# Turning the normalised rows of a dense stage: TensorE transposes in fp32 or DMA transposes in 2-byte types

### What does this kernel compute?

```python
def fake_quant(x, scale, zp):
    return (clip(round(x / scale + zp), 0, 255) - zp) * scale

x = layernorm(x + y @ w_proj.T)                       # "proj"
x = layernorm(x + fake_quant(x) @ fake_quant(ctx))    # "quant"
base   = x @ W_base.T + b_base                        # "ffn"
z      = einsum('bth,erh->bter', x, A)                # 16 experts, rank 8
alpha  = softmax(log(prior + EPS) + x @ router_W.T + router_b)
x = layernorm(x + base + sum_e alpha_e * 2 * (z_e @ Bm_e.T))
```

### Which lines change?

TensorE no longer turns the rows of proj and quant items. For a proj item ACT applies scale and zero point to the fp32 rows (tokens on partitions), DVE clips and rounds them to bf16 right after the LayerNorm's rows, and a DMA transpose from SyncE's queue writes qaT. For a quant item ACT writes the high fp16 rows, DVE the low ones at the start of the next item (in an ffn item after the router), and two DMA transposes write xT. The rows of ffn items are turned as before. The buffers affine and q_rows lie over xoT and xo; x_rows is new. The load of w_q1 stands behind all the transposes in SyncE's program.

```diff
-        MID, END = {2: 0, 4: 2, 6: 4, 8: 6, 10: 8, 11: 10}, {2: 1, 4: 3, 6: 5, 8: 7, 10: 9}
+        MID = {8: 6, 10: 8, 11: 10}
...
-        affine, clip = sb("affine", [P, 2, HALF], F32), sb("clip", [P, 2, HALF], F32)
+        affine = m.xoT[:, :, :].rearrange("p k t -> p (k t)")
+        q_rows = m.xo[:, :].bitcast(BF16).rearrange("p (n c) -> p n c", n=2)
+        x_rows = sb("x_rows", [P, 2, 2, C], F16)
...
@@ sync
+                for layer, t in SEQ:
+                    at = slice(t * P, (t + 1) * P)
+                    if layer == "proj":
+                        sp.wait_ge(rounded, t + 1)
+                        sp.dma_start(qaT[:, :, at], q_rows[:, t % 2, :], transpose=True).then_inc(qa_in[t], 16)
+                    if layer == "quant":
+                        for z, done in ((0, rows_hi), (1, rows_lo)):
+                            sp.wait_ge(done, t + 1)
+                            sp.dma_start(m.xT[:, t, :, z, :], x_rows[:, t % 2, z, :], transpose=True).then_inc(xs_in[t], 16)
                 sp.wait_ge(mm_ready, 2 * AT["proj", TT - 1] + 2)
                 sp.dma_start(m.s1[:, :, :], d["w_q1"]).then_inc(next_in, 16)
@@ tensor
-                    if layer != "proj":
-                        before = AT["proj" if layer == "quant" else "quant", t]
-                        pe.wait_ge(t_lo, 2 * before + 2)
                     if layer == "quant":
+                        pe.wait_ge(qa_in[t], 16)
...
                     if layer == "ffn":
+                        pe.wait_ge(xs_in[t], 32)
...
-                    if n in END:
-                        turn(END[n])
@@ scalar
+                def rows_affine(n):
+                    t = SEQ[n][1]
+                    act.wait_ge(ln.normed, n + 1)
+                    wait(act, rounded, t)
+                    act.activation(affine, ln.rows[:, n % 2, :], ACT.Identity, bias=m.q1_zp[:, 0:1], scale=m.q1_inv[:, 0:1])\
+                        .then_inc(affined, 1)
+                    act.activation(m.x[:, t, :], ln.rows[:, n % 2, :], ACT.Copy).then_inc(saved, 1)
+
+                def rows_split(n):
+                    t = SEQ[n][1]
+                    act.wait_ge(ln.normed, n + 1)
+                    if t >= 2:
+                        act.wait_ge(xs_in[t - 2], 32)
+                    act.activation(x_rows[:, t % 2, 0, :], ln.rows[:, n % 2, :], ACT.Copy).then_inc(rows_hi, 1)
+                    act.activation(m.x[:, t, :], ln.rows[:, n % 2, :], ACT.Copy).then_inc(saved, 1)
@@ vector
+                def rows_rounded(t):
+                    dve.wait_ge(affined, t + 1)
+                    dve.tensor_scalar(affine, affine, 0.0, 255.0, ALU.max, ALU.min).then_inc(clipped, 1)
+                    if t >= 2:
+                        dve.wait_ge(qa_in[t - 2], 16)
+                    dve.wait_ge(clipped, t + 1)
+                    dve.tensor_scalar(q_rows[:, t % 2, :], affine, MAGIC, MAGIC + 128.0, ALU.add, ALU.subtract).then_inc(rounded, 1)
+
+                def rows_low(n):
+                    t = SEQ[n][1]
+                    dve.wait_ge(rows_hi, t + 1)
+                    if t >= 2:
+                        dve.wait_ge(xs_in[t - 2], 32)
+                    dve.tensor_tensor(x_rows[:, t % 2, 1, :], ln.rows[:, n % 2, :], x_rows[:, t % 2, 0, :], ALU.subtract).then_inc(rows_lo, 1)
...
                     if n in MID:
                         rows_turned(MID[n])
+                    if n and SEQ[n - 1][0] == "quant":
+                        rows_low(n - 1)
                     if layer == "ffn":
                         router_lo(t)
...
-                    if n in END:
-                        rows_turned(END[n])
...
                     ln.dve_rows(dve, n, free)
+                    if layer == "proj":
+                        rows_rounded(t)
```

More of the change, by code:

```diff
@@ L858, in stage_dense @@
         z_ready, z_turned, z_hi, z_lo = sem("z_ready"), sem("z_turned"), sem("z_hi"), sem("z_lo")
-        turned, t_hi, clipped, t_lo = sem("turned"), sem("t_hi"), sem("clipped"), sem("t_lo")
+        turned, t_lo = sem("turned"), sem("t_lo")
+        affined, clipped, rounded, rows_hi, rows_lo = (sem(n) for n in ("affined", "clipped", "rounded", "rows_hi", "rows_lo"))
+        qa_in, xs_in = ([sem(f"{n}{t}") for t in range(TT)] for n in ("qa_in", "xs_in"))
         saved, biased, owned = sem("saved"), sem("biased"), sem("owned")
@@ L870, in stage_dense @@
         CONSTS_AT = 2
-        def splits_before(n):
-            return sum(layer != "ffn" for layer, _ in SEQ[:n])
         with nc.Block() as block:
@@ L906, in turn @@
                 def turn(n):
+                    t = SEQ[n][1]
                     pe.wait_ge(ln.normed, n + 1)
                     for h in range(2):
-                        wait(pe, t_lo, 2 * n - 1 + h)
+                        wait(pe, t_lo, 2 * t - 1 + h)
                         for k in range(4):
@@ L963, in keys_values @@
                 def keys_values(t):
-                    pe.wait_ge(t_lo, 2 * AT["ffn", t] + 2)
+                    pe.wait_ge(t_lo, 2 * t + 2)
                     wait(pe, kvt_done, t - 1)
@@ L986, in rows_turned @@
                 def rows_turned(n):
-                    layer, t = SEQ[n]
+                    t = SEQ[n][1]
                     act.wait_ge(ln.normed, n + 1)
[L989 to L993, removed]
+                    act.activation(m.x[:, t, :], ln.rows[:, n % 2, :], ACT.Copy, scale=sel[:, ORDER[t]:ORDER[t] + 1]).then_inc(saved, 1)
@@ L994, in rows_turned @@
                     for h in range(2):
[L995 to L1005, removed]
+                        act.wait_ge(turned, 2 * t + h + 1)
@@ new lines, in rows_turned @@
+                        act.activation(m.x3T[:, t, 4 * h:4 * h + 4, :], tr[h][:, :].rearrange("p (k t) -> p k t", k=4), ACT.Copy).then_inc(t_lo, 1)
+                def rows_affine(n):
[5 more added lines that the diff above has]
+                    act.activation(m.x[:, t, :], ln.rows[:, n % 2, :], ACT.Copy).then_inc(saved, 1)
@@ L1016, in _ @@
                         rows_turned(MID[n])
+                    if n and SEQ[n - 1][0] == "quant":
+                        rows_split(n - 1)
                     if layer == "ffn":
@@ L1025, in _ @@
                         act.activation(prior[:, :], prior[:, :], ACT.Ln).then_inc(ln_done, 1)
-                    if n in END:
-                        rows_turned(END[n])
+                    if layer == "proj":
+                        rows_affine(n)
                 keys_values(0)
@@ L1081, in rows_turned @@
                 def rows_turned(n):
-                    layer, t = SEQ[n]
+                    t = SEQ[n][1]
                     for h in range(2):
[L1084 to L1101, removed]
-                        else:
-                            split_lo(dve, m.xT[:, t, 4 * h:4 * h + 4, 1, :], tr[h][:, :].rearrange("p (k t) -> p k t", k=4), 1.0,
-                                     m.xT[:, t, 4 * h:4 * h + 4, 0, :]).then_inc(t_lo, 1)
@@ new lines, in rows_turned @@
+                        dve.wait_ge(t_lo, 2 * t + h + 1)
+                        wait(dve, own_turned, 2 * (t - 1) + h + 1)
+                        own, new = m.xoT[:, 4 * h:4 * h + 4, :], m.x3T[:, t, 4 * h:4 * h + 4, :]
+                        if t == 0:
+                            dve.tensor_scalar(own, new, sel[:, ORDER[0]:ORDER[0] + 1], None, ALU.mult).then_inc(own_turned, 1)
+                        else:
+                            dve.scalar_tensor_tensor(out=own, in0=new, scalar=sel[:, ORDER[t]:ORDER[t] + 1], in1=own,
+                                                     op0=ALU.mult, op1=ALU.add).then_inc(own_turned, 1)
@@ L1146, in _ @@
                                                      op0=ALU.mult, op1=ALU.add).then_inc(q_sum, 1)
-                    free = ((turned, 2 * (n - 1)), (saved, n - 1))
+                    free = ((saved, n - 1),) + (((turned, 2 * (SEQ[n - 2][1] + 1)),) if n >= 2 and SEQ[n - 2][0] == "ffn" else ())
                     for h in range(2):
@@ L1168, in rows_saved @@
                     if layer == "ffn" and t:
+                        if t == 1:
+                            pool.wait_ge(qa_in[TT - 1], 16)
                         wait(pool, owned, t - 1)
```

### Where does the old version spend its time?

The page is one execution under the profiler, slowest core; times in us unless marked ns, Lnnn a source line. Parts: engine busy times, 40 slices in busy tenths (PEclk is TensorE's granted clock), DMA queues, the critical chain, the costliest instruction groups (busy, mean ns, idle before and its releaser), DMA issues. The chain is left out here.

```text
span 594.0 us, 13157 instructions; the slowest of 8 cores (578.1 to 594.0 us)
## 1 busy us (share of the span) xinstructions
PE 517.2 (87%) x4798; PEld 314.7 (53%) x4798; DVE 442.8 (75%) x1124; ACT 339.7 (57%) x814; POOL 245.0 (41%) x320
## 2 busy tenths in 40 slices
PE   3878789999999999987988999989969896998972
PEld 1443545555555556543544555555856674894430
DVE  2657959898989897968757888786358796775665
ACT  3558769797979797767515321331249893666120
POOL 0473857778787875220000022123337750405200
PEclk9997979999999999997999999999998899789978
DMA  8866999998988967976914160000399903359300
GB/s 207 257 157 133 167 171 150 198 168 178 176 173 170 203 123 150 219 124 126 189 46 151 34 250 1 2 1 0 133 361 255 314 4 132 154 213 212 73 0 35
DMA packets 101552, 86.29 MB, mean 145 GB/s; under 512 B 90096, under 2 KB 91504, under 8 KB 99952
## 3 DMA queue, kind: packets, MB, share of 16 engines
q1 hardware_dynamic: 98832, 72.47, 52.3%
q0 software_dynamic: 2464, 12.85, 8.9%
q10 hardware_dynamic: 192, 0.13, 0.1%
HBM read 66.29 MB, written 0.52 MB: 112 GB/s over the span
## 5 line engine op out<-in xcount | busy, mean ns | idle before, releaser
L318 PE MATMUL bank<-wb_h,xT 128*128 128x384 f16 x512 | 151.3, 341 | 12.5 <-DVE wb_l L76 10.6
L531 ACT ACTIVATE a_probs<-bank,a_nmax 128x128 f16<-128x128 f32 (+3 forms) x128 | 68.5, 535 | 33.6 <-DVE a_nmax L573 27.8
L318 PE MATMUL bank<-wb_l,xT 128*128 128x384 f16 x256 | 87.2, 341 | 0.0
L573 DVE CUSTOM_DVE_ANT_0 bank<-bank,a_bias 128x128 f32<-128x128 f32 (+3 forms) x128 | 60.5, 511 | 23.5 <-PE bank L361 20.0
L318 PEld LDWEIGHTS bank<-wb_h,xT 128*128 128x128 f16 x512 | 51.4, 100 | 48.9 <-DVE wb_l L76 12.7
L532 ACT ACTIVATE bank<-bank,a_nmax 128x128 f32<-128x128 f32 (+3 forms) x128 | 65.4, 511 | 0.0
L76 DVE SCALAR_TENSOR_TENSOR a_probs<-bank,a_probs 128x128 f16<-128x128 f32 (+3 forms) x128 | 61.0, 481 | 0.5 <-ACT bank L532 0.4
L731 POOL TENSOR_TENSOR a_t<-a_qk,a_cos 128x256 f32<-128x256 f32 x32 | 25.5, 798 | 73.7 <-ACT a_qk L487 53.1
L293 PE MATMUL bank<-a_v_h,a_probsT 128*128 128x32 f16 x320 | 38.3, 180 | 9.3 <-DVE yT_l L76 5.2
L293 PEld LDWEIGHTS bank<-a_v_h,a_probsT 128*128 128x128 f16 x320 | 27.4, 97 | 30.5 <-issue 14.7
L816 POOL TENSOR_TENSOR de_rstd<-de_ve,de_half 128x1 f32<-128x1 f32 x12 | 6.6, 549 | 84.2 <-DVE de_ve L797 84.2
(11 more groups left out here) (319 smaller groups left out, 1496.3 us busy)
## 6 DMA issues: line engine op xcount, KB each, us to landing
x<-in_w_attn POOLq DMA_DIRECT2D x24, 384.0 KB, 4.7
s<-in_w_q SPq DMA_DIRECT2D x1, 4096.0 KB, 14.1
l_s<-in_w_xq SPq DMA_DIRECT2D x4, 1024.0 KB, 10.3
l_s<-in_w_o SPq DMA_DIRECT2D x1, 4096.0 KB, 20.9
s<-in_w_xk SPq DMA_DIRECT2D x1, 4096.0 KB, 25.8
l_s<-in_ctxT SPq DMA_DIRECT2D x1, 4096.0 KB, 13.4
x<-in_w_attn SPq DMA_DIRECT2D x8, 384.0 KB, 8.7
l_s<-in_ctx_rows SPq DMA_DIRECT2D x1, 3072.0 KB, 9.8
```

The lines of the kernel that those rows point to most:

```text
L318: mm = pe.matmul(LIN[i % 2][:, 0:QKV], m.xT[:, i, k, int(p == 2), :], (w_l if p == 1 else w_h)[:, lg % 2, k, :], start=(n == 0), stop=(n = ...
L531: act.activation(probs[:, u % RING, 0:n], SC[u % 4][:, 0:n], ACT.Exp, bias=shift, scale=-1.0).then_inc(exp_hi, 1)
L573: dve.tensor_tensor_reduce(SC[u % 4][:, 0:n], SC[u % 4][:, 0:n], bias[:, T - n:T], -1.0, BIG, ALU.add, ALU.min, nmax[:, u % RING:u % RING ...
```

### How fast was the old version?

| what | before |
|---|---|
| three runs, median (range) | 597.91 us (596.41 to 598.52) |
| profiled execution, its span on the slowest core | 594.0 us |
| spans of the eight cores | 578.1 to 594.0 us |
| granted TensorE clock, mean of the slowest core | 0.953 |
| whole span, busy: PE / DVE / ACT / POOL | 517.2 / 442.8 / 339.7 / 245.0 us |
| 296 to 424 us, busy: PE / DVE / ACT / POOL | 119.86 / 94.38 / 37.25 / 24.03 of 128 us |
| granted clock from 296 to 424 us | 1.00 in every 4 us |
| transposing DMA of the attention stage (a_probsT, 200 to 260 us), issue to landing, median | 3.5 us |
| w_q1 load (4096 KB) in the dense stage, issue to landing | 14.1 us |

### What did the forecast say?

It took VectorE to set the pace up to the first ffn item, though TensorE is busier over the whole dense stage. 3.5 us later at zT_l, less 2 late, gave about 1.4 us slower: 599.3 us, range 594.5 to 603.0.

### Did it help?

The kernel now needs 1.6% more time.

The changed kernel took 608.28 us in the median where the kernel before took 598.21 us in the same session; the ratio is 1.0163, with a 95% interval of [1.0109, 1.0218]. The ratio compares fast runs alone, and two of the six runs behind the 608.28 us, of 608.67 and 641.93 us, were slow ones. In a second session the change took 599.86 us against 595.03 us, ratio 1.0098 [1.0062, 1.0134]. So it is slower by 1.0 to 1.6%.

The account below looks back on a forecast made before the run.

Parts of the forecast that it names:

- Up to the first ffn item VectorE sets the pace, so the six transposed items ahead of it return nothing.: Dense stage before zT_l: VectorE decides the pace, so six of the eight removed turns return nearly nothing.
- Four waits for the affine pass, 1.25 us each.: After each proj item's rows VectorE waits for ScalarE's affine pass, 1.25 us with handover, 5.0 us in all.
- 1.2 us of them vanish in the wait for constants.: Some 1.2 us of the first two affine waits vanish in VectorE's existing 2.0 us wait for constants.
- The last proj item's clip and round move ahead of the router, 1.7 us.: Before zT_l on VectorE: four halves of 0.43 us, or 1.7 us, move ahead of the router.
- A 2.0 us collision with GpSimd may vanish.: VectorE's normalised rows, 2.83 us beside a GpSimd addition, may lose a 2.0 us collision as the order shifts.
- Together 3.5 us later at zT_l.: Sum of the terms put before VectorE up to zT_l: 5.0 + 1.7 - 1.2 - 2.0 = 3.5 us later.
- Late in the stage the change wins 2 us: 1 us for the two turns that stood in z's latency, 1 us for looser order.: Late dense stage: 1 us won for the last two removed turns, 1 us for looser order.
- The DMA transposes hide.: The new DMA transposes, 3.5 us to landing for the attention's, should hide and cost nothing.
- The later weight load hides: The weight load of 14.1 us, now issued later, should hide.

### Why was the prediction right in direction and too small in size?

The dense stage runs twelve items, and an ffn item needs a small value z (its low half is zT_l), which VectorE makes out of TensorE's first products and TensorE multiplies at the item's end. "Early" is here the part up to the first zT_l, "late" the part from there to the stage's last product.

The kernel became slower by 1.6% (1.0% in a second session) because the 8.5 us of transposes that TensorE no longer does were not what the stage waited for, while the new route lengthened what it did wait for. Early, VectorE now stands four times for ScalarE's affine pass, 1.31 us each, and the first zT_l comes 53.3 to 53.9 us after the stage's first sums on every core, where the mean was 50.6 us. Late, the operand turned by DMA comes 1.4 us after TensorE is ready for it, which makes the late part 64.0 instead of 62.9 us; and on the four cores (three in the second session) where TensorE's granted clock also falls to its lower level behind the longer waits, it is 67.8 to 68.1 us. TensorE's idle time in the stage rose from 8.0 to 16.3 us. The stage grew by 6.0 us in the mean of the cores (113.4 to 119.4): 2.9 us early and 3.1 us late, of which 1.1 us is on every core and 2.0 us is the low clock's share (4.0 us on four of eight).

- *Up to the first ffn item VectorE sets the pace, so the six transposed items ahead of it return nothing.* Right for the outcome. With the 64 removed transposes put back as dead work the first zT_l stayed at 53.6 us after the stage's first sums, and the kernel was not slower (ratio to before 1.0056, the change 1.0163 and 1.0098). But in the kernel before it held on four cores only, 47.6 to 49.7 us; on the four where TensorE's clock had fallen early, zT_l came at 51.9 to 54.0 us, and after the change those cores were between 0.5 us sooner and 1.5 us later.
- *Four waits for the affine pass, 1.25 us each.* Right: four of 1.31 us.
- *1.2 us of them vanish in the wait for constants.* Right on the core it was read from, where that wait fell from 2.00 to 0.58 us. Three other cores had no such wait, and there the first zT_l came 5.7 to 6.2 us later.
- *The last proj item's clip and round move ahead of the router, 1.7 us.* They move, but not ahead of anything that counts: before, they already stood between the router and zT_l (one of the four passes begins at 355.60 us, zT_l at 356.73 us). From the router's start to zT_l it was 3.96 us and is 2.83 us. VectorE's whole work up to zT_l grew by 0.5 us on that core, 40.16 to 40.65 us: each clip and round takes 0.3 us less in whole rows, and the low rows of a second quant item now stand ahead of zT_l.
- *A 2.0 us collision with GpSimd may vanish.* Wrong: four rows of 2.8 us are found on each core before and after. The Trainium skill's SBUF — State Buffer (Who interferes with whom) says that VectorE and GpSimd share a port pair as an exclusive lock held for a whole instruction; the 2.83 us where others take 0.81 agree.
- *Together 3.5 us later at zT_l.* On the core of the rows it was 53.3 - 49.7 = 3.6 us, by luck: waits grew by 3.1 us where the terms had 3.8, work by 0.5 us where they had 1.7, and the 2.0 us that were to be gained did not come. On the other cores it was between 0.5 us sooner and 6.2 us later.
- *Late in the stage the change wins 2 us: 1 us for the two turns that stood in z's latency, 1 us for looser order.* This is the step that failed. The late part went from 62.9 to 66.0 us in the mean, a loss of 3.1 us, and nothing is won on any core: 1.1 us are lost where the clock stays up, 4.9 to 5.2 us where it falls. The turn in z's latency was free already (2.68 us from z's transpose to its products with it, 2.47 us without), since zT_l waits for VectorE, which had been given the low rows (1.21 us) ahead of it; and xT then came 1.4 us late by DMA (0.8 to 1.4 us where the clock was low), so that the stretch from the third to the fourth zT_l went from 15.0 to 16.6 us. With the quant rows turned by TensorE again it is 15.0 us. The forecast had no term for the clock.
- *The DMA transposes hide.* Wrong in part: TensorE waits for the turned rows 5 to 9 us in all on cores 0 and 6. Most land in 3.0 to 3.6 us, but the first one of the stage, beside the loads of the constants, in 6.0 to 9.5 us. *The later weight load hides*: right, it landed before the stage's end and no wait for it shows.

The metric takes the slowest core, so it asks which cores the low clock strikes and not the mean: in both profiles the three slowest cores are among those where it fell late. Of the clock the Trainium skill's TensorE: Matmul & The Clock Gate (What's actually happening) says that "the default state is throttled, and activity releases the throttle", between 1.2 and 2.4 GHz. The traces agree: on core 6 the granted clock went from 1.00 to 0.50 behind a wait of 2.20 us for z, before the wait for xT began, and the same order holds on all seven cores of the two profiles where it fell there. Not all of the lost clock cost time. Of the 5.5 us lost in the stage (1.3 before), 3.0 lie ahead of the first zT_l, and there cores that lost 1.7 us and cores that lost 5.1 us reach zT_l within 0.6 us of each other.

What the single parts show: with only the proj rows quantised this way the kernel lost 0.75%, with only the quant rows nothing that can be measured (0.9987 [0.9956, 1.0019]); the two stages grew by 3.3 and 0.2 us, and with both by 5.6 to 6.0. About half of the missing 2.0 to 2.4 us is early, where the kernel with only the quant rows was 1.3 us ahead of before and VectorE's waits now allow no such gain. For the late half the low clock is the likely reading, since with dead work in the gaps the wait for z is 1.34 instead of 2.20 us, the clock lost after the first zT_l falls from 2.6 to 0.2 us, and the stage to 117.9 us; but the dead work changed all the gaps at once, and no run held the clock without touching anything else. The cores that fall at the first zT_l are those on which TensorE also waited 1.3 to 1.6 us for the router's result just before, and the same cores fall again at the third; why the others do not fall at the third, with a gap of 2.20 us that looks alike, stays open, as does the difference of 0.6% between the two timings of the same kernel and the 3.6 us that the slowest core took longer behind the stage. Moving the rounding behind other work brought the first zT_l only 1.9 us sooner, as 2.7 of the 5.2 us came back as a wait for constants; moving the high and low rows ahead of the router turned the wait for DMA into one for z and made it no faster (1.0160). So no single wait was found whose removal gives the time back: in each of these runs another wait in the chain through ScalarE and VectorE took its place.

### What carries over to other kernels?

Before work is taken off the busiest engine, find who ends its waits: beside an in-order engine that is nearly as full, freed time becomes idle time, and a transpose that stands in another value's latency costs nothing to keep. Read the pace on several cores, not on one. Then price every wait that the new route puts into that engine's program, above all those before a small value that others need at once. And add a term for TensorE's clock whenever gaps get longer or closer together.

### What did the runs show of the hardware?

- 64 dead fp32 transposes of 128x128 in a stage of 118 us made the kernel no slower, and with them the clock lost in the stage was 1.9 us instead of 5.5.
- In the changed kernel a fall of the clock late in the stage lasted about 3.5 us at the first zT_l and about 7 us at the third, with products of 128x512 at 0.64 instead of 0.38 us; the cores that had both spent 67.8 to 68.1 us on the late part, the others 64.0 us. The one at the third began behind a wait of 2.20 us for z, on seven of the sixteen cores of two profiles, all of which had this wait.
- A DMA transpose of 128x1024 in a 2-byte type, SBUF to SBUF, landed 3.0 to 3.6 us after its issue; the first of the stage, issued while constants were loading, took 6.0 to 9.5 us.
- VectorE's clip over 128x1024 fp32 takes 0.69 us in one operation where two of 128x512 took 0.42 us each.
